# A residual moved from TensorE to VectorE, and weights prepared ahead at two seams

## The diff under test

In layer 0 the matmul of x with the identity is gone; VectorE adds PSUM, bias and residual in one operation, and ScalarE makes the fp16 high part from the result in SBUF. In layer 1, VectorE splits the first qkv weights ahead of the pointwise blocks, and TensorE's waits for constants stand where these are used. In round u = 12 the transpose is issued one step ahead. The last stage's weights are loaded, scaled, cast and split during the last convolution, in the buffers of x1, and stay there.

```diff
-                def project(m, par, n, slot, b, n_turn):
+                def project(m, par, n, slot, n_turn):
...
                     for t in range(CT):
-                        nc.tensor.matmul(slot[:, 0, :], w[:, t, ct * P:(ct + 1) * P], oc[par][:, t, cols],
-                                         start=(t == 0), stop=False)
-                    nc.tensor.matmul(slot[:, 0, :], ident[:], xr[:, ct, cols], start=False, stop=True).then_inc(x_ready, 1)
+                        last = nc.tensor.matmul(slot[:, 0, :], w[:, t, ct * P:(ct + 1) * P], oc[par][:, t, cols],
+                                                start=(t == 0), stop=(t == CT - 1))
+                    last.then_inc(x_ready, 1)
...
-                def evac_proj(b, m, n, slot):
-                    act.wait_ge(x_ready, n + 1)
-
-                    act.wait_ge(out_st[m % 2], 48 * (4 * b + m // 2) + 48)
-                    for dst in (ys[m % 2], xh[m % 2]):
-                        last = nc.scalar.activation(dst[:], slot[:, 0, :], ACT.Identity, bias=pbias[:, m // 2:m // 2 + 1])
-                    last.then_inc(x_evac, 1)
+                def high(b, m):
+                    act.wait_ge(y_made, 8 * b + m + 1)
+                    nc.scalar.activation(xh[m % 2][:], ys[m % 2][:], ACT.Copy).then_inc(x_evac, 1)
...
+                def residual(b, m, n, slot):
+
+                    dve.wait_ge(x_ready, n + 1)
+                    if m == 0:
+                        dve.wait_ge(xr_in, 16 * (b + 1))
+                    dve.wait_ge(out_st[m % 2], 48 * (4 * b + m // 2) + 48)
+                    res = xr[:, m // 2, (m % 2) * HALF:(m % 2 + 1) * HALF]
+                    nc.vector.scalar_tensor_tensor(ys[m % 2][:], slot[:, 0, :], pbias[:, m // 2:m // 2 + 1], res,
+                                                   ALU.add, ALU.add).then_inc(y_made, 1)
...
                                 if j == (0 if h == 7 else 3) and h > 1:
                                     residual_low(h - 2, xnum(b, ("proj", h - 2)) + 1)
+                                if j == 3 and h > 0 or j == 5 and h == 7:
+                                    key = ("proj", h - 1 if j == 3 else 7)
+                                    residual(b - 1, key[1], xnum(b, key), xslot(b, key, first))
...
+                    if u == UN - 1:
+                        sp.wait_ge(x_ready, ring["qkv", u, B - 1] + 1)
+                        src = io["w_proj1"].rearrange("(a t p) o -> a p t o", p=P, a=2)
+                        for i in range(2):
+                            sp.dma_start(wp32[i], src[i]).then_inc(keep["wp_in"], 16)
...
-                pe.wait_ge(consts_in, 18 * 16)
-                pe.wait_ge(cleared, 1)
-                pe.wait_ge(blocks, 1)
...
+                def projection(c):
+
+                    i = (c - 1) % 2
+                    if c < 3:
+                        act.wait_ge(keep["wp_in"], 32)
+                        nc.scalar.activation(wp32[i], wp32[i], ACT.Copy, scale=W_SCALE).then_inc(keep["wp_scaled"], 1)
+                    else:
+                        act.wait_ge(keep["wp_scaled"], 2)
+                        nc.scalar.activation(wph[:, CT * i:CT * (i + 1), :], wp32[i], ACT.Copy).then_inc(keep["wp_scaled"], 1)
...
                             convolved(u, c)
+                            if u == UN - 1 and 1 <= c <= 4:
+                                projection(c)
...
+                weights(0)
                 dve.wait_ge(consts_in, 18 * 16)
                 for u in range(UN):
                     last = nc.vector.tensor_tensor(
...
                 last.then_inc(blocks, 1)
-                weights(0)
...
-                        if u > 0 and b < B:
+                        if u == UN:
+                            for ahead in ((0, 1) if b == 0 else (b + 1,)):
+                                if ahead < B:
+                                    by_channel(u - 1, ahead)
+                        elif u > 0 and b < B:
                             by_channel(u - 1, b)
...
+                    if u == UN - 1:
+                        for i in range(2):
+                            part = slice(CT * i, CT * (i + 1))
+                            dve.wait_ge(keep["wp_scaled"], 3 + i)
+                            nc.vector.tensor_tensor(wpl[:, part, :], wp32[i], wph[:, part, :], ALU.subtract).then_inc(keep["wp_split"], 1)
...
-                sp.dma_start(w32, io["w_proj1"].rearrange("(t p) o -> p t o", p=P)).then_inc(w_in, 16)
                 load_att(0)
...
-                act.wait_ge(w_in, 16)
-                nc.scalar.activation(w32, w32, ACT.Copy, scale=W_SCALE).then_inc(w_scaled, 1)
-                act.wait_ge(w_scaled, 1)
-                nc.scalar.activation(wh[:], w32, ACT.Copy).then_inc(w_scaled, 1)
...
-                dve.wait_ge(w_scaled, 2)
-                nc.vector.tensor_tensor(wl[:], w32, wh[:], ALU.subtract).then_inc(w_split, 1)
```

More of the change, by code:

```diff
@@ L499, in attention0 @@
         o_norm = sem("c_o_norm")
+        y_made = sem("c_y_made")
         res_done = sem("c_res_done")
@@ L733, in project @@
                         pe.wait_ge(x_evac, n_turn + 1)
-                        pe.wait_ge(xr_in, 16 * (b + 1))
                     ct, half = m // 2, m % 2
@@ L773, in body @@
                                 elif key[0] == "proj":
-                                    project(key[1], 1 - par, n, slot, b - 1, xnum(b, ("turn", 3), first))
+                                    project(key[1], 1 - par, n, slot, xnum(b, ("turn", 3), first))
                                 else:
@@ L782, in _ @@
                 for m in range(8):
-                    project(m, (B - 1) % 2, TAIL + 1 + m, ps_x[(TAIL + 1 + m) % 2], B - 1, TAIL)
+                    project(m, (B - 1) % 2, TAIL + 1 + m, ps_x[(TAIL + 1 + m) % 2], TAIL)
             @block.scalar
@@ L837, in _ @@
                         integers(h, m, 1)
-                act.wait_ge(proj_in, 2 * 16)
                 def body(b, par, first, last):
@@ L861, in body @@
                                 elif key[0] == "proj":
-                                    evac_proj(b - 1, key[1], n, slot)
+                                    high(b - 1, key[1])
                                 else:
@@ L871, in _ @@
                 for m in range(8):
-                    evac_proj(B - 1, m, TAIL + 1 + m, ps_x[(TAIL + 1 + m) % 2])
+                    high(B - 1, m)
             @block.vector
@@ L944, in _ @@
                 ch.close()
+                dve.wait_ge(proj_in, 2 * 16)
                 VSTEPS = (0, 1, 2, 6)
@@ L984, in _ @@
                 for m in range(8):
+                    residual(B - 1, m, TAIL + 1 + m, ps_x[(TAIL + 1 + m) % 2])
                     residual_low(m, TAIL + 1 + m + 1)
@@ L1005, in linear_attention @@
         ident = sb("ident1", [P, P])
-        xh = [sb(f"x1_high_in{i}", [P, CT, N], FP16) for i in range(2)]
-        xl = [sb(f"x1_low_in{i}", [P, CT, N], FP16) for i in range(2)]
+        xh, xl = [[t[:, i] for t in keep["x_pair"]] for i in range(2)]
         raw = [sb(f"qkv1_{i}", [P, N]) for i in range(2)]
@@ L1100, in linear_attention @@
         out_keys, back_keys = list(out_no), list(back_no)
+        wp32, wph, wpl = projection_weights(keep)
         def flat(t):
@@ L1165, in load_x1 @@
                         sp.wait_ge(x_ready, ring["qkv", (m - 2) // B, (m - 2) % B] + 1)
-                    sp.dma_start(xh[m % 2][:], io["x1_high"][b]).then_inc(x1_in[m % 2], 16)
-                    sp.dma_start(xl[m % 2][:], io["x1_low"][b]).then_inc(x1_in[m % 2], 16)
+                    sp.dma_start(xh[m % 2], io["x1_high"][b]).then_inc(x1_in[m % 2], 16)
+                    sp.dma_start(xl[m % 2], io["x1_low"][b]).then_inc(x1_in[m % 2], 16)
                 def load_k(half, j, b):
@@ L1245, in turn @@
                     free_slot(key)
+                    if u == 0 and b == 0:
+                        pe.wait_ge(consts_in, 18 * 16)
                     pe.wait_ge(act_evac, act_no["qkv", u, b] + 1)
@@ L1257, in conv @@
                         pe.wait_ge(img_made, B * (u + 1))
+                    if u == 0 and c == 0:
+                        pe.wait_ge(cleared, 1)
                     pe.wait_ge(tap_cut, m + 1)
@@ L1274, in point @@
                     pe.wait_ge(cv_made, B * u + b + 1)
+                    if u == 0 and b == 0:
+                        pe.wait_ge(blocks, 1)
                     src = cv[b % 2]
@@ L1520, in project_and_normalise @@
         y = sb("y", [P, B, CT, N])
-        w32 = y[:, B - 1, :, :].rearrange("p t n -> p (t n)").rearrange("p (t o) -> p t o", t=KT)
-        wh = sb("w_proj1_high", [P, KT, C], FP16)
-        wl = sb("w_proj1_low", [P, KT, C], FP16)
+        w32, wh, wl = projection_weights(keep)
         ah = [sb(f"att_high_in{i}", [P, KT, HALF], FP16) for i in range(2)]
         al = [sb(f"att_low_in{i}", [P, KT, HALF], FP16) for i in range(2)]
-        x = [sb(f"x1_in{i}", [P, 2, N]) for i in range(XT)]
```

(21 more changed lines are left out.)

## The computation

```python
# layer 0
a = attention(fake_quant(q), fake_quant(k), fake_quant(v))      # 8 heads of 64 channels
a = jnp.einsum('oc,bct->bot', proj_w, a) + proj_b[None, :, None]
x = xf + a                                                       # the residual
# layer 1
qkv = jnp.einsum('oc,bchw->bohw', w_qkv, x)
qkv_ms = jnp.concatenate([qkv, aggreg(qkv, w_dw, w_pw)], axis=1) # 5x5 depthwise, then 8x8 pointwise
out = relu_linear_att(qkv_ms)                                    # 64 heads of 8 channels, twice
out = jnp.einsum('oc,bchw->bohw', w_proj, out)
out = batch_norm(out) * bn_gamma + bn_beta + x
```

## The kernel as it stood

| what | value |
|---|---|
| median of 3 runs | 3933.0 us (3929.59 to 3934.13) |
| the profiled execution | 3935.61 us, span 3933.8 us |
| busy over the span: TensorE, VectorE, ScalarE, GpSimd | 88%, 52%, 42%, 33% |
| from 1000 to 1500 us (attention): the same four | 438.75, 392.53, 359.51, 403.72 us |
| 1850 to 1950 us (layer 0 to layer 1): TensorE busy, granted clock | 63.32 us, 0.85 |
| 3400 to 3500 us (round u = 12): TensorE busy, granted clock | 45.06 us, 0.75 |
| w_proj in the last stage: load issued, ScalarE scale, ScalarE cast, VectorE subtraction | at 3492.68 us; 3.62, 3.62, 4.43 us |

### Its profile

The page is one execution under the profiler, slowest core; times in us unless marked ns, Lnnn a source line. Parts: engine busy times, 40 slices in busy tenths (PEclk is TensorE's granted clock), DMA queues, the critical chain, the costliest instruction groups (busy, mean ns, idle before and its releaser), DMA issues. The chain is left out here.

```text
span 3933.8 us, 73246 instructions
## 1 busy us (share of the span) xinstructions
PE 3479.8 (88%) x29712; PEld 2084.4 (53%) x29712; DVE 2055.2 (52%) x2834; ACT 1643.4 (42%) x1646; POOL 1300.8 (33%) x1040
## 2 busy tenths in 40 slices
PE   6999967888888988899699999999999999759991
PEld 3444424554454544555376767776766677524440
DVE  5665657787787877874122562245334435321114
ACT  4233227776676767775222332223322323211114
POOL 3011119888787878887000110011000100000001
PEclk9999978999999999999899999999999999879995
DMA  5333230112312123121687677667866776223337
GB/s 202 124 145 123 102 145 34 54 57 87 109 45 93 60 88 109 44 82 60 227 296 240 235 272 271 226 214 269 295 219 230 243 289 227 68 94 105 107 118 309
DMA packets 200287, 621.13 MB, mean 158 GB/s; under 512 B 22500, under 2 KB 78436, under 8 KB 172312
## 3 DMA queue, kind: packets, MB, share of 16 engines
q1 hardware_dynamic: 172016, 517.51, 37.9%
q0 software_dynamic: 27584, 98.57, 6.6%
q10 hardware_dynamic: 360, 0.37, 0.0%
HBM read 446.14 MB, written 169.86 MB: 157 GB/s over the span
## 5 line engine op out<-in xcount | busy, mean ns | idle before, releaser
L586 POOL TENSOR_TENSOR exp_lo<-exp 128x1024 bf16<-128x1024 f32 x512 | 1017.4, 2013 | 227.4 <-ACT exp L849 226.4
L904 DVE TENSOR_REDUCE max_parts<-ps_s 128x1 f32<-128x512 f32 x1024 | 655.9, 683 | 258.4 <-PE ps_s L677 250.7
L849 ACT ACTIVATE exp<-ps_x,score_scale 128x1024 f32<-128x1024 f32 x512 | 560.3, 1113 | 129.4 <-PE ps_x L699 120.5
L677 PE MATMUL ps_s<-k_int,q_int 128*128 128x512 bf16 x1024 | 357.8, 399 | 83.3 <-DVE max_parts L904 53.3
L1265 PE MATMUL ps_x<-rows_of_x,tap_band 64*64 64x256 f32 x7680 | 426.7, 379 | 0.9 <-issue 0.9
L1446 DVE STREAM_TRANSPOSE conv<-conv_of_x 128x1024 f32<-128x1024 f32 x96 | 184.6, 1924 | 421.5 <-ACT conv_of_x L1392 421.5
L1434 DVE STREAM_TRANSPOSE rows_of_x<-qkv 128x1024 f32<-128x1024 f32 x96 | 190.3, 1982 | 361.7 <-ACT qkv L1350 247.9
L1265 PEld LDWEIGHTS ps_x<-rows_of_x,tap_band 64*64 64x64 f32 x7680 | 315.7, 132 | 108.6 <-issue 4.3
L715 PE MATMUL ps_o<-v_int,exp 128*128 128x65 bf16 x4096 | 327.6, 196 | 36.9 <-DVE o_t L925 32.7
L699 PE MATMUL ps_x<-q_int,k_int 128*128 128x512 bf16 x1024 | 320.8, 396 | 42.6 <-ACT exp L849 30.9
L715 PEld LDWEIGHTS ps_o<-v_int,exp 128*128 128x128 bf16 x4096 | 297.0, 100 | 107.5 <-issue 28.6
(11 more groups left out here) (161 smaller groups left out, 5749.0 us busy)
## 6 DMA issues: line engine op xcount, KB each, us to landing
x_high_in<-x_high SPq DMA_DIRECT2D x96, 1024.0 KB, 5.3
x_low_in<-x_low SPq DMA_DIRECT2D x96, 1024.0 KB, 8.2
tap_band<-tap_table_scr SPq DMA_DIRECT2D x384, 170.0 KB, 3.5
qk_scr<-qkv_stage SPq DMA_DIRECT2D x64, 512.0 KB, 2.6
k_relu_t_scr<-k_relu_t POOLq DMA_DIRECT2D x64, 512.0 KB, 7.1
k_relu_t_back<-k_relu_t_scr SPq DMA_DIRECT2D x64, 512.0 KB, 7.7
v_scr<-qkv_stage SPq DMA_DIRECT2D x32, 512.0 KB, 2.6
q_pair<-qk_scr SPq DMA_DIRECT2D x32, 512.0 KB, 4.6
```

Of the source, the lines that this page charges most:

```text
L586: nc.gpsimd.tensor_tensor(ex_lo[j][:], ex[j][:], ex[j][:].bitcast(BF16)[:, 1::2], ALU.subtract).then_inc(lo_made, 1)
L677: nc.tensor.matmul(ps_s[half][:], qa[h % 4][:, i * P:(i + 1) * P], ka[h % 4][:, half * HALF:(half + 1) * HALF], start=True, stop=True).the ...
L849: nc.scalar.activation(ex[j][:], flat(xslot(b, key, first)[:]), ACT.Exp, scale=keep["score_scale"][:]).then_inc(x_evac, 1)
L904: nc.vector.tensor_reduce(part[h % 2][:, u // 2, u % 2:u % 2 + 1], ps_s[u % 2][:], AX.X, ALU.max).then_inc(s_max, 1)
```

## Timing with the edit

The edit saved 1.8% of the run time.

The kernel after the change takes 3861.6 us (median of 4 runs, 3858.88 to 3864.92) against 3933.3 us before (also of 4, with one run more than in the table above): a ratio of 0.982, with a 95% interval of 0.9803 to 0.9837. The profiled execution has a span of 3861.5 us, against 3933.8 us.

The account below looks back on a forecast made before the run. The prediction took TensorE as attention's fullest engine, already waiting for ScalarE's x_high cast, with further TensorE waits in the last stage and seams. Savings of 7 + 15 + 33 + 14 + 12 = 81 us gave 3852 us, range 3822 to 3882.

Parts of the forecast that it names:

- The last round: Last linear-attention stage: issuing the transpose one step ahead takes it off the chain; steps take 6 to 7 us, saving 33 us.
- The eight projections after attention: Layer 0 after attention, nothing beside them: dropping the identity passes saves about 0.85 us each, 7 us.
- The projections within attention: Layer 0's other 56 projections: of a possible 48 us, 15 us counted, as the longer x_high chain offsets most.
- The seam between the layers: Before layer 1: with the subtraction ahead of the constants, the first qkv product begins once its inputs land, saving 12 us.
- The seam before the last stage: With projection weights prepared beside the convolution, only barrier and first attention tiles remain, some 20 us: 14 us saved.
- The strongest way to a slower kernel: Late VectorE residuals lose 1.5 us net in 56 steps, 84 us against 66 elsewhere: 3951 us; chance of slower 0.02.

## Looking back

### Why the prediction was right, and where it was not

The kernel was forecast at 3852 us (3822 to 3882) and takes 3861.6 us: 72 us were gained where 81 were forecast. The main cause of the outcome is the order of the transposes in the last linear-attention round, 36.2 of the 72.3 us between the two traces. With the transposes put back into their steps and the rest of the change kept, the kernel took 3894.5 us, and the round 89.8 us, as before the change, in place of 53.5 us.

- **The last round, forecast 33 us, measured 36.2 us: right in its cause, with some luck in its size.** The forecast took the transpose out of the chain division, transpose, pointwise matmul, and expected steps of TensorE's 6 to 7 us in place of 11.6 us; they take 5.7 us, where they took 11.3 to 12.5 us. It counted a wait of 5.05 us in each of eight steps; the trace of before has about 5.0 us in six steps and 3.2 us at the start, 33.2 us in all. And it left out that TensorE's clock would rise. The waits had held it at 0.79 of full speed (1.2 GHz in a part of the time, 2.4 GHz else); without them it is 1.00, and the four pointwise passes take 1.96 us and not 3.75 us. VectorE is now the fuller engine (28.9 us of 31 us, TensorE 26.4 us). With the transposes back in place and idle matmuls put into the waits, the clock was 0.99 and the round took 83.0 us in place of 89.8 us, though the idle matmuls cost 4.6 us in its first step. So some 11.5 us of the gain go with the clock, and some 25 us are the order itself. The Trainium skill's page "TensorE: Matmul & The Clock Gate", section "HAM oscillation — how this bites in real kernels", describes such a pattern for a kernel that waits for loads: short bursts of matmuls between waits, each of which starts at the slow clock. These traces agree for waits on a transpose: the four passes behind such a wait took 3.75 us.

- **The eight projections after attention, forecast 7 us, measured 8.0 us: right.** Nothing runs beside them: TensorE's time for the identity matmul, 0.86 us each (a step fell from 4.29 to 3.43 us), is the kernel's time, 6.9 of the 8.0 us.

- **The projections within attention, forecast 15 of 48 us, measured 10.5 us (10 to 18 us over the four traces with the same layer 0): near, by luck.** The forecast said that the longer chain to ScalarE's cast of the sum to fp16 (x_high), with VectorE coming late behind the subtraction that makes the low part of the piece before, would use up most of what the matmul saves. VectorE does come late: in heads 2, 4 and 6 the step with the projection went from 7.24 to 7.79 us, though TensorE does 0.86 us less in it. But two things were wrong. The new operation was sized by the subtraction's 1.45 us; it takes 0.74 to 0.75 us in every case. And the chain is not what held these heads. With VectorE's new operation put ahead of the subtraction that step fell to 6.55 us and the kernel still took 3861.8 us; with the residual left out of the kernel it fell to 6.38 us, and the kernel took 3850.1 us. In both ScalarE then waited longer, four steps on, for the next q and k pair (53.2 and 54.9 us between 700 and 1830 us, in place of 32.3 us): that load stood in SyncE's queue behind the stores of a piece, and these behind that same subtraction. With the loads one store earlier in the queue the kernel took 3843.3 us, and with VectorE's operation put first as well 3808.4 us. So the pace of the heads with a pair load was set by the queue's order, a wait that the forecast had not looked at; the trace of before had 38.9 us of it on ScalarE between 700 and 1830 us. The heads without such a load (3 and 5) lost the gain to VectorE's lateness: 18.2 us after, 17.5 us with its operation put first, 17.1 us with both edits. What attention did gain is head 7, where two projections fall and the subtraction stands elsewhere: 24.1 to 22.5 us, once in each of seven samples.

- **The seam between the layers, forecast 12 us, measured 5.5 us (3 to 6 us over the seven traces with this seam): the step that failed most.** The forecast had the first product with the qkv weights begin once its inputs land, as the subtraction that makes their low part stands earlier; it does, 12.9 us earlier. That this carries through to the first convolution was wrong: 7.5 us are lost on the way. The third product waits 9.9 us for its sample, whose load stands behind 2 MB of taps, the convolution's weights, and the round up to the first convolution moves 25 MB at 298 GB/s before and 319 GB/s after. With the taps put behind the first samples the third product waited 1.3 us, but the convolution came only 4.0 us earlier, with the 25 MB at 340 GB/s. So the order of the loads is a part of the loss; that the round's traffic sets the rest fits these rates, but no run tests it.

- **The seam before the last stage, forecast 14 us, measured 12.1 us: right.** The projection weights' 11.7 us on ScalarE and VectorE and their load are out of the way; TensorE's wait there fell from 34.8 us to 22.6 us of barrier and first attention tiles, where 20 were estimated.

- **The strongest way to a slower kernel**, VectorE coming so late that each of 56 projections loses 1.5 us net, did not come about: the worst heads' projection step grew by 0.55 us, and the heads as a whole stayed at 21 us.

### What to carry to other kernels

When a step of an in-order loop gets shorter and the loop does not, add up the steps of one turn in both traces: the step that grows as another shrinks names the pacing path. Look for it in the DMA queues as well as on the engines: a load that needs only a free buffer should not stand in a queue behind a store that needs a result. And an operation that feeds the next engine belongs ahead of one that only feeds a store.

### What was not expected of the hardware

- The same subtraction of two SBUF tiles (128x512) takes 0.68 us at best and 2.08 us at worst, with a median of 1.67 us in the kernel after; put behind the residual, its median is 0.68 us. What GpSimd does beside it tells the two apart: of the 64 in the kernel after, the 27 that no 128x1024 subtraction of GpSimd overlaps take 0.68 to 0.69 us, and the 34 that one overlaps for most of their time take 0.87 to 2.08 us, with a median of 1.89 us. The residual itself, with one input in PSUM and one in SBUF, takes 0.737 to 0.752 us throughout, GpSimd busy or not. The Trainium skill's page "GPSIMD Engine Reference", section "Specifications", states that GpSimd shares its SBUF interfaces with VectorE and that VectorE operations with two SBUF inputs contend there; these numbers agree.
- Matmuls whose result nobody read made a chain faster: four in each of seven steps raised the clock from 0.78 to 0.99, and the round that held them fell from 89.8 to 83.0 us.
